# Attention on one core: moving row-maximum matmuls and the last score tile of a head

**Trace summary.** How to read it: one execution, slowest core, us unless ns; L and a number is a source line. 1 busy time by engine, 2 the same in 40 slices (tenths; PEclk the granted TensorE clock), 3 DMA queues, 4 the chain that set the end, 5 groups by cost and what they waited for, 6 DMA issues and landing times. The chain is left out here.

```text
span 2734.0 us, 31999 instructions
## 1 busy us (share of the span) xinstructions
PE 2641.5 (97%) x11376; PEld 1786.7 (65%) x11376; DVE 1616.0 (59%) x2679; ACT 1307.6 (48%) x1833; POOL 1521.6 (56%) x819
## 2 busy tenths in 40 slices
PE   7999999999999999999999999999669999999999
PEld 5665656666565666656566665655358888888887
DVE  6455455445545544554554455455278787878785
ACT  3355346335534634453454445345245565556554
POOL 3576477567647756764765676477423333333333
PEclk9999999999999999999999999999889999999999
DMA  2221122122112212221221222113322322222220
GB/s 96 63 51 47 36 77 54 41 70 51 47 36 76 53 42 70 49 49 32 78 55 42 72 49 50 32 47 90 116 92 80 105 80 104 81 103 81 103 77 31
DMA packets 108409, 178.32 MB, mean 65 GB/s; under 512 B 22400, under 2 KB 22912, under 8 KB 108288
## 3 DMA queue, kind: packets, MB, share of 16 engines
q1 hardware_dynamic: 108288, 176.75, 22.6%
HBM read 92.02 MB, written 50.59 MB: 52 GB/s over the span
## 5 line engine op out<-in xcount | busy, mean ns | idle before, releaser
L324 POOL TENSOR_TENSOR acc<-acc,probs 128x1024 f32<-128x1024 f32 x384 | 913.9, 2380 | 258.8 <-ACT probs L623 225.4
L418 DVE TENSOR_REDUCE half_max<-ps_max 128x1 f32<-128x512 f32 x1024 | 670.1, 685 | 454.6 <-PE ps_max L782 444.0
L623 ACT ACTIVATE probs<-ps_st 128x1024 f32<-128x1024 f32 x512 | 522.1, 1023 | 636.2 <-PE ps_st L803 585.2
L814 PE MATMUL ps_o<-probs,v 128*64 128x512 f32 x2048 | 467.7, 598 | 0.0
L802 PE MATMUL ps_st<-qA,kA 128*128 128x512 f32 x1024 | 413.0, 403 | 4.8 <-DMA qB<-max_row 2.4
L782 PE MATMUL ps_max<-kA,qA 128*128 128x512 f32 x1024 | 401.4, 426 | 16.7 <-DVE half_max L418 9.9
L803 PE MATMUL ps_st<-qB,kB 65*128 65x512 f32 x1024 | 405.8, 396 | 0.0
L782 PEld LDWEIGHTS ps_max<-kA,qA 128*128 128x128 f32 x1024 | 187.8, 188 | 188.3 <-DVE half_max L418 84.4
L814 PEld LDWEIGHTS ps_o<-probs,v 128*64 128x64 f32 x2048 | 135.8, 136 | 258.0 <-issue 242.5
L320 POOL TENSOR_TENSOR acc<-probs 128x1024 f32<-128x1024 f32 x64 | 153.1, 2392 | 190.2 <-ACT probs L623 190.0
L802 PEld LDWEIGHTS ps_st<-qA,kA 128*128 128x128 f32 x1024 | 193.6, 189 | 88.3 <-issue 43.1
(11 more groups left out here) (174 smaller groups left out, 4554.3 us busy)
## 6 DMA issues: line engine op xcount, KB each, us to landing
stage<-in_L_attn_x_dram SPq DMA_DIRECT2D x32, 512.0 KB, 5.6
qA<-qA SPq DMA_DIRECT2D x128, 128.0 KB, 2.3
kB<-kA SPq DMA_DIRECT2D x128, 128.0 KB, 2.4
o_hi_scratch<-spare SPq DMA_DIRECT2D x128, 128.0 KB, 2.4
o_lo_scratch<-oT SPq DMA_DIRECT2D x128, 128.0 KB, 2.4
o_hi<-o_hi_scratch SPq DMA_DIRECT2D x16, 1024.0 KB, 5.5
o_lo<-o_lo_scratch SPq DMA_DIRECT2D x16, 1024.0 KB, 7.7
xc<-in_L_attn_x_dram SPq DMA_DIRECT2D x16, 1024.0 KB, 5.3
```

The costliest lines, as they stand in the source:

```text
L324: pool.tensor_tensor(acc[:, :], acc[:, :], probs[:, j, :], ALU.add).then_inc(acc_done, 1)
L418: dve.tensor_reduce(half_max[:, r, kh:kh + 1], ps_max[(j + 1) % 2][:, :], AX_X, ALU.max).then_inc(max_done, 1)
L623: act.activation(probs[:, j, :], ps_st[j % 2][:, :], ACT.Exp).then_inc(exp_done, 1)
L814: ins = pe.matmul(ps_o[half * DH:(half + 1) * DH, :], v[:, j, hd * DH:(hd + 1) * DH], probs[:, j, half * HALF:(half + 1) * HALF], start=(j ...
```

**Old kernel.**

| what | value |
|---|---|
| median of 3 runs | 2739.26 us (2735.75 to 3273.92) |
| time of the profiled execution | 2735.82 us |
| its span | 2734.0 us |
| PE busy | 2641.5 us (97%) |
| DVE, ACT, POOL busy | 1616.0, 1307.6, 1521.6 us |
| row matmuls (L782) | 1024, mean 426 ns |
| maxima (L418) | 1024, mean 685 ns |
| exponents (L623) | 512, mean 1023 ns |
| additions (L324) | 384, mean 2380 ns |
| row matmuls, first and last start | 32.9 and 1919.3 us |

**Reference program.**

```python
# x: (8, 1024, 512); 8 heads of 64; two sub-blocks, attention first
x = x + attn(layernorm(x), ...)
x = x + ffn(layernorm(x), ...)

# attn
qk = x @ W_qk + b_qk
q, k = (qk[..., 0], qk[..., 1])
v = (x @ W_v + b_v).reshape(b, s, H, D_HEAD)
sim = jnp.einsum('bihd,bjhd->bhij', q, k) * scale
attn = jax.nn.softmax(sim, axis=-1)
o = jnp.einsum('bhij,bjhd->bihd', attn, v)
y = _layernorm(o @ W_out + b_out, ln_gamma, ln_beta)
return (y + x) * RSQRT2
```

**Patch.** In a plain head, the row tiles 6 and 7 and 12 to 15 stand singly between two-matmul pieces (sixths) of the projection, and the last score tile is moved behind them, to the end of the head. The first head of a batch puts row tiles 5 and 6 between thirds of a V tile and row tile 15 within the projection. The seventh head alternates row tiles 9 to 14 with sixths of the projection and ends with the last score tile. In the eighth head the second score tile comes ahead of the projection, tiles 4 to 7 come one step later, and ScalarE takes two exponents instead of one ahead of the copy of the projection.

```diff
--- before.py
+++ after.py
@@ -699,9 +699,9 @@
                     store_xT_hi(b + 1, 6, turn_bank(6))
                     store_xT_hi(b + 1, 7, turn_bank(7))
                     store_o_hi(b, h - 2)
-                    exponent(b, h, 0, 1)
+                    exponent(b, h, 0, 2)
                     store_qk_hi(b, h + 1, 1)
-                    exponent(b, h, 1, TT)
+                    exponent(b, h, 2, TT)
 
                 def head(b, h, last):
                     place = h % HEADS
@@ -881,25 +881,38 @@
                     more = not (last and h == HEADS - 2)
                     if more:
                         free_of_qk(b, h + 1, 1)
-                        project_qk(b, h + 2, 0, 0, 4)
-                    rows(b, h + 1, 6, 8)
+                        project_qk(b, h + 2, 0, 0, 2)
+                    rows(b, h + 1, 6, 7)
+                    if more:
+                        project_qk(b, h + 2, 0, 2, 4)
+                    rows(b, h + 1, 7, 8)
                     scores(b, h, 5, 6)
                     rows(b, h + 1, 8, 10)
                     p_at_v(b, h, 0)
                     rows(b, h + 1, 10, 12)
                     scores(b, h, 6, 7)
-                    rows(b, h + 1, 12, 14)
+                    rows(b, h + 1, 12, 13)
+                    if more:
+                        project_qk(b, h + 2, 0, 4, 6)
+                    rows(b, h + 1, 13, 14)
+                    if more:
+                        project_qk(b, h + 2, 0, 6, 8)
+                    rows(b, h + 1, 14, 15)
+                    if more:
+                        project_qk(b, h + 2, 0, 8, 10)
+                    rows(b, h + 1, 15, 16)
+                    if more:
+                        project_qk(b, h + 2, 0, 10, 12)
                     scores(b, h, 7, 8)
-                    rows(b, h + 1, 14, 16)
-                    if more:
-                        project_qk(b, h + 2, 0, 4, 12)
 
                 def late_v_head(b, h):
                     bb = b + h // HEADS
                     front(b, h)
-                    rows(b, h + 1, 5, 7)
                     free_of_qk(b, h + 1, 1)
-                    project_v(bb, 4)
+                    for i in range(3):
+                        project_v(bb, 4, 4 * i, 4 * i + 4)
+                        if i < 2:
+                            rows(b, h + 1, 5 + i, 6 + i)
                     scores(b, h, 4, 5)
                     rows(b, h + 1, 7, 9)
                     free_of_v(bb, 4)
@@ -915,9 +928,11 @@
                     project_v(bb, 7)
                     rows(b, h + 1, 12, 14)
                     scores(b, h, 7, 8)
-                    rows(b, h + 1, 14, 16)
+                    rows(b, h + 1, 14, 15)
                     free_of_v(bb, 7)
-                    project_qk(b, h + 2, 0, 0, 12)
+                    project_qk(b, h + 2, 0, 0, 4)
+                    rows(b, h + 1, 15, 16)
+                    project_qk(b, h + 2, 0, 4, 12)
 
                 def turning_head(b, h):
                     begin_head(b, h)
@@ -951,15 +966,12 @@
                     p_at_v(b, h, 0)
                     rows(b, h + 1, 7, 9)
                     scores(b, h, 6, 7)
-                    rows(b, h + 1, 9, 11)
                     free_of_xhat(b + 1, 5)
-                    project_qk(b, h + 2, 0, 0, 4)
-                    rows(b, h + 1, 11, 12)
+                    for n in range(6):
+                        rows(b, h + 1, 9 + n, 10 + n)
+                        project_qk(b, h + 2, 0, 2 * n, 2 * n + 2)
+                    rows(b, h + 1, 15, 16)
                     scores(b, h, 7, 8)
-                    rows(b, h + 1, 12, 14)
-                    project_qk(b, h + 2, 0, 4, 8)
-                    rows(b, h + 1, 14, 16)
-                    project_qk(b, h + 2, 0, 8, 12)
 
                 def early_v_head(b, h):
                     begin_head(b, h)
@@ -968,36 +980,35 @@
                     pe.wait_ge(max_row_done, 8 * b + h + 1)
                     turn_xhat(b + 1, 7, turn_bank(7))
                     rows(b, h + 1, 0, 1)
-                    scores(b, h, 0, 1)
+                    scores(b, h, 0, 2)
                     free_of_xhat(b + 1, 7)
                     rows(b, h + 1, 1, 2)
                     project_qk(b, h + 1, 1, 0, 6)
                     rows(b, h + 1, 2, 3)
                     project_qk(b, h + 1, 1, 6, 12)
-                    scores(b, h, 1, 2)
                     rows(b, h + 1, 3, 4)
                     scores(b, h, 2, 3)
                     rows(b, h + 1, 4, 5)
                     scores(b, h, 3, 4)
-                    rows(b, h + 1, 5, 6)
-                    scores(b, h, 4, 5)
-                    rows(b, h + 1, 6, 7)
+                    rows(b, h + 1, 5, 7)
                     p_at_v(b, h, 0)
                     free_of_qk(b, h + 1, 1)
                     project_v(b + 1, 0)
                     rows(b, h + 1, 7, 9)
-                    scores(b, h, 5, 6)
+                    scores(b, h, 4, 5)
                     free_of_v(b + 1, 0)
                     project_v(b + 1, 1)
                     rows(b, h + 1, 9, 11)
-                    scores(b, h, 6, 7)
+                    scores(b, h, 5, 6)
                     free_of_v(b + 1, 1)
                     project_v(b + 1, 2)
                     rows(b, h + 1, 11, 13)
-                    scores(b, h, 7, 8)
+                    scores(b, h, 6, 7)
                     free_of_v(b + 1, 2)
                     project_v(b + 1, 3)
-                    rows(b, h + 1, 13, 15)
+                    rows(b, h + 1, 13, 14)
+                    scores(b, h, 7, 8)
+                    rows(b, h + 1, 14, 15)
                     free_of_v(b + 1, 3)
                     project_qk(b, h + 2, 0, 0, 4)
                     rows(b, h + 1, 15, 16)
```

**Effect.** The kernel now needs 1.2% less time.

| | kernel before | changed kernel |
|---|---|---|
| median | 2737.72 us (2735.75 to 2739.26, and one of 3273.92) | 2705.52 us (2704.53 to 2706.09) |
| profiled execution, its span | 2735.82 us, 2734.0 us | 2705.34 us, 2703.6 us |

The changed kernel is faster by 31 to 32 us: the ratio is 0.9884, with a 95% interval of 0.9865 to 0.9904. One of the four executions of the kernel before was far slower than the others and does not count in the ratio; without it the median of before is 2736.18 us.

What follows compares the result with a forecast made beforehand. The prediction took TensorE's order of work to bound the attention pass, with only breaks in its rhythm to win. Savings of 26 us and costs of 18 us gave -8 us: 2731 us, between 2714 and 2749 us.

Steps and rivals of the forecast that it cites:

- TensorE's order bounds the pass, and breaks at row tiles are what can be won: Attention pass: matmuls start every 0.23 us, other engines have slack; largest avoidable breaks are loads awaiting maxima, 77.3 us.
- First heads save 0.25 us each: First heads of a batch: eight save 0.25 us each; together with the seventh heads 5 us.
- Plain heads save 0.52 us: Plain heads: the second of tiles 12 and 13, and tile 9, no longer wait; 0.52 us in 41 heads, 21 us.
- The summing matmul slips by 0.25 us in 48 heads, 12 us: Next head's start: later last exponent and addition delay the summing matmul about 0.25 us after plain and seventh heads, 12 us.
- Eighth heads lose 0.9 us each, 6 us: Eighth heads: projection ends 0.93 us later relative to row tile 5, whose load waits for it; seven heads, 6 us.

Runs made afterwards that it cites:

- the best version: Changed kernel with the last score tile ahead of the last sixth in plain heads and eighth heads reordered: 2688.11 us, ratio 0.9820 to the kernel before.

**Why the prediction was too small.**

The change made the kernel about 31 us faster where 8 us were forecast. By the lengths of the heads, 15.0 us of it came from the 41 plain heads, 13.7 us from the eight first heads of a batch and 3.2 us from the seven seventh heads; the eighth heads gave and lost nothing (+0.4 us). The main cause of the miss is the first head. The forecast gave it 0.25 us eight times, 2 us, which is about the price of one late load in a plain head. Its row tiles 5 and 6 waited for far more: on VectorE the maxima that free their buffers stood behind two copies of the projection (0.76 and 0.74 us) and a reciprocal (0.33 us), and three row matmuls took 2.51 us instead of 0.70. With the V tile in thirds around them all but 0.6 us of this wait is covered. Changing this kind of head alone took the kernel before down by 13 us, and putting the pair back in the changed kernel cost 14 us; three falls of the clock (below) make 4.7 of the 13.0 us between the spans of those two.

Point by point:

- *TensorE's order bounds the pass, and breaks at row tiles are what can be won.* Right. Loads standing for a maximum fell from 205 times and 77.3 us to 63 times and 24.3 us, and the span by 30.4 us. The page "TensorE: Matmul & The Clock Gate" of the Trainium skill (section "Step-by-step: what each phase is for") says that the engine can pull weight loads ahead of running matmuls. The trace agrees with what this means for a wait: a load that stood 0.41 us pushed its matmul back by only about 0.25 us.
- *First heads save 0.25 us each.* This is the step that failed, by size: 1.55 us each. About 1.2 us came from tiles 4 to 6; the rest from the last pair of the head, which took 0.93 us where two starts take 0.46, and whose second tile was moved into the projection. The forecast names no row of this kind of head. Its own row on the waits gave a longest one of 1.2 us, three times the 0.35 and 0.41 us that it had read in a plain head, and that longest wait is the one of row tile 5 here.
- *Plain heads save 0.52 us.* Right: 0.52 us in the plain heads whose summing matmul does not slip (26.20 to 25.68 us). But placing the row tiles singly, with the last score tile left where it was, gave only 0.28 us, because the transposition then waited for the joined maxima; the move of the last score tile to the end, which was booked as a pure cost, covers that wait.
- *The summing matmul slips by 0.25 us in 48 heads, 12 us.* Right in mechanism, but about half the sum: each of the 40 heads that follow a plain head is 0.17 us longer, 7 us, and the heads that follow a seventh pay nothing. The 0.25 us did not come out of the forecast's own terms: 0.2 + 1.03 + 2.45 is 3.68 us, no later than the matmul had started before. Measured, the addition ended at 3.67 us and the matmul started 0.14 us after that, at 3.81 us. A last addition of half the width gave 6.5 us back, and the last score tile placed ahead of the last sixth of the projection 5.8 us.
- *Eighth heads lose 0.9 us each, 6 us.* Wrong in the sum: the forecast counted the loss and not what the same reordering wins. Row tile 4 did lose its 0.93 us, and tiles 5 and 6, now a pair, 0.36 us more; but a break of 0.6 us ahead of row tile 1 went, and one of 0.5 us behind tiles 13 and 14, and the seven heads together took 0.4 us more. With their old order the changed kernel took 2704.84 us instead of 2705.52 us.

With the measured sizes the sum is -13.7 (first heads) -15.0 (plain) -3.2 (seventh) +0.4 (eighth) = -31.5 us, and 1.1 us more outside these heads.

A small part of the first heads' gain is the clock: 1.5 of the 13.7 us in the two profiles compared. In the kernel before, and in every variant that kept the first heads' break of 1.8 us (1.6 us in the program's first head), a stretch of 3.4 us at half the granted clock followed it in some of them: once in the profile of before, and 5, 2 and 3 times in three variants, 11 of 32 heads in all. In the eight kernels without this break (64 such heads) it never fell at this place. Each stretch cost 1.55 us: the V tile after the break took 4.34 us instead of 2.79. The page "TensorE: Matmul & The Clock Gate" of the Trainium skill (section "Terms") gives the penalty as the throttled time times the share of pulses held back, which would make 1.7 us by estimate; the measured 1.55 us is near it. How often it fell in the timed runs without a profile is not known. The spread of before (2734.93 to 2741.93 us in one set of runs) beside that of the best version (2687.16 to 2688.24 us) fits a varying number, but this was not shown, and two changed versions without this break spread as far (2697.69 to 2704.07 and 2698.16 to 2703.80 us).

**What to carry to other kernels.**

Cost a change to each kind of iteration from rows of that kind: here the kind that occurs 8 times in 64 gave nearly as much as the one that occurs 41 times (13.7 and 15.0 us). When a matmul waits for another engine's result, read what stands ahead of that result in the other engine's queue, and put matmuls that need none of it into the gap. A tile moved out of the way has two effects, on what it fed and on what it now covers; book both.

**What the hardware showed.**

- After a break of 1.8 us (1.6 in the program's first head) in which TensorE ran three matmuls, the granted clock fell to half for about 3.4 us in 11 of 32 cases, on a TensorE that was otherwise at work all the time; each such fall cost 1.55 us. No run shows what decides in which heads it falls. In the changed order of the eighth heads, with breaks of 1.25 and 0.56 us one score tile apart, one profile of four had it, twice in 28 heads; in two profiles with these breaks shortened to 0.33 and 0.11 us (14 heads) it did not fall, which is too few to tell the two apart. In five of the twelve profiles it also fell in the program's first head, at 54 to 56 us, ahead of the place of the break.
- The summing matmul started 0.14 us after the end of the GpSimd addition that released it (849.02 to 849.16 us): an engine that is busy 56% of the span still held TensorE up near the start of 40 heads.
